# Two pairs of tiles of x loaded in 120 and 8 rows where three were loaded in 126 and 2, and 14 short transfers

### Which function is being tuned?

```python
idx_i, idx_j = np.triu_indices(F, k=1)          # F = 32, 496 pairs
vi = inputs[:, idx_i, :]                        # inputs: (2048, 32, 64) fp32
vj = inputs[:, idx_j, :]
vidots = jnp.einsum('bpd,pde->bpe', vi, W)      # W: (496, 64, 64) fp32
return vidots * vj                              # (2048, 496, 64), 260 MB
```

### What does the change do?

The first transfer of a cut pair has 120 rows and not 126, the second 8 and not 2, and pairs 4 and 6 are cut, not pairs 2, 4 and 6. Behind each cut pair a transfer of 9 rows of `words` follows. At its end, ScalarE issues 14 transfers of 2 to 15 rows, with 16 bytes times the number of rows in each row, into a tile that nothing reads, and waits for them.

```diff
-X_CUT = 126
-SHIFT = 5
+SKIPPED = 4
+PARTED = (4, 6)
+X_CUT = 120
+SHIFT = SKIPPED + 1
+RETURN = 16 + SHIFT - (SKIPPED + ROWS - X_CUT)
+CUTS = (SHIFT,) + (RETURN,) * len(PARTED) + (16 - SHIFT,)
+MARK = 4
...
 def x_rows(pair):
 
-    cuts = (0, X_CUT, ROWS) if pair % 2 == 0 else (0, ROWS)
+    cuts = (0, X_CUT, ROWS) if pair in PARTED else (0, ROWS)
     return list(zip(cuts, cuts[1:]))
...
-        words = sbuf("words", [16, 2, X_BATCH, D], fp32)
+        words = sbuf("words", [16, len(CUTS), X_BATCH, D], fp32)
+        marks = sbuf("marks", [16, MARK * 16 * 15 // 2], fp32)
...
+            for rows in range(2, 16):
+                at = MARK * rows * (rows - 1) // 2
+                nc.scalar.dma_start(marks[0:rows, at:at + MARK * rows], x[0, 0:rows, 0:MARK * rows]).then_inc(
+                    marks_loaded, 16)
+            act.wait_ge(marks_loaded, 16 * len(range(2, 16)))
...
-            load_words(SHIFT, 0)
+            n = 0
+            load_words(CUTS[n], n)
             for tile in range(X_BUFS, TILES, X_BATCH):
...
+                if tile // X_BATCH in PARTED:
+                    n += 1
+                    load_words(CUTS[n], n)
-            load_words(16 - SHIFT, 1)
-            for n in range(2):
+            load_words(CUTS[n + 1], n + 1)
+            for n in range(len(CUTS)):
                 pool.wait_ge(words_loaded[n], 16)
```

More of the change, by code:

```diff
@@ L136, in bilinear_kernel @@
         pair_loaded = [sem(f"pair_loaded{b}") for b in range(X_BUFS // X_BATCH)]
-        words_loaded = [sem(f"words_loaded{n}") for n in range(2)]
+        words_loaded = [sem(f"words_loaded{n}") for n in range(len(CUTS))]
+        marks_loaded = sem("marks_loaded")
         x_head_loaded = sem("x_head_loaded")
```

### What does the profiler show before the change?

The page is one execution under the profiler, slowest core; times in us unless marked ns, Lnnn a source line. Parts: engine busy times, 40 slices in busy tenths (PEclk is TensorE's granted clock), DMA queues, the critical chain, the costliest instruction groups (busy, mean ns, idle before and its releaser), DMA issues.

```text
span 672.5 us, 7566 instructions
## 1 busy us (share of the span) xinstructions
PE 580.3 (86%) x3136; PEld 318.1 (47%) x3136; DVE 596.2 (89%) x992; ACT 98.1 (15%) x97; POOL 8.2 (1%) x17
## 2 busy tenths in 40 slices
PE   4989997899988998899997999879997989999960
PEld 3554453545435454454544545354453644545430
DVE  1989998899989999799997999789997989999990
ACT  2111110111101111020111102111020111102000
POOL 0000000000000000000000000000000000000000
PEclk9999999999999999799998999989999899999995
DMA  8999999999999999999999999999999999999997
GB/s 348 433 431 435 431 420 428 427 439 430 422 433 428 431 437 418 415 434 432 430 419 432 430 430 436 403 435 430 430 424 424 431 434 424 437 429 430 428 436 333
DMA packets 13058, 285.44 MB, mean 424 GB/s; under 512 B 1616, under 2 KB 1632, under 8 KB 2144
## 3 DMA queue, kind: packets, MB, share of 16 engines
q1 hardware_dynamic: 11088, 272.37, 94.9%
q0 software_dynamic: 1936, 12.59, 4.5%
HBM read 24.91 MB, written 260.05 MB: 424 GB/s over the span
## 4 chain that ended last, share of the span: by engine, by line
DMA 68%; DVE 26%; PE 2%; issue 1%; ACT 0%; DVEq 0%
DMA y<-ring 68%; DVE ring L279 26%; PE psum L208 1%; DMA x_sb<-x 1%; PE psum L193 0%; ACT x_t L263 0%; ACT x_t L261 0%; ACT x_t L262 0%; DVEq L250 0%; DVEq L111 0%
## 5 line engine op out<-in xcount | busy, mean ns | idle before, releaser
L279 DVE TENSOR_TENSOR ring<-psum,x_sb 128x256 f32<-128x256 f32 (+14 forms) x992 | 596.2, 676 | 58.1 <-DMA y<-ring 43.4
L208 PE MATMUL psum<-w_sb,x_t 64*128 64x512 f32 (+7 forms) x2880 | 545.3, 497 | 63.0 <-DVE ring L279 46.8
L208 PEld LDWEIGHTS psum<-w_sb,x_t 64*128 64x128 f32 x2880 | 290.0, 190 | 300.4 <-DVE ring L279 234.1
L261 ACT COPY x_t<-psum 128x1024 f32<-128x1024 f32 x32 | 32.4, 1012 | 523.7 <-PE psum L193 523.7
L193 PEld LDWEIGHTS psum<-ident,x_sb 128*128 128x128 f32 x256 | 28.1, 143 | 31.8 <-DVE ring L279 25.4
L193 PE MATMUL psum<-ident,x_sb 128*128 128x128 f32 x256 | 35.8, 284 | 7.2 <-DMA x_sb<-x 5.5
L262 ACT COPY x_t<-psum 64x1024 f32<-64x1024 f32 x32 | 32.3, 1009 | 0.4
L263 ACT COPY x_t<-psum 64x1024 f32<-64x1024 f32 x32 | 32.1, 1004 | 0.4
L301 POOL DMA_DIRECT2D x_sb<-x x9 | 6.2, 691 | 489.7 <-DVE ring L279 489.7
L261 ACT ACT_TABLE_LOAD x1 | 1.3, 1283 | 0.7 <-PEq L318 0.7
L291 POOL DMA_DIRECT2D words<-x x2 | 1.3, 628 | 0.3 <-issue 0.3
## 6 DMA issues: line engine op xcount, KB each, us to landing
y<-ring SPq DMA_DIRECT2D x64, 3968.0 KB, 17.9
x_sb<-x POOLq DMA_DIRECT2D x3, 2048.0 KB, 30.0
x_sb<-x POOLq DMA_DIRECT2D x3, 2016.0 KB, 31.5
w_sb<-w SPq DMA_DIRECT2D x4, 1024.0 KB, 12.6
x_sb<-x SPq DMA_DIRECT2D x3, 1024.0 KB, 24.5
w_sb<-w SPq DMA_DIRECT2D x2, 1280.0 KB, 19.2
w_sb<-w SPq DMA_DIRECT2D x1, 768.0 KB, 7.7
x_sb<-x SPq DMA_DIRECT2D x1, 544.0 KB, 4.6
```

Of the source, the lines that this page charges most:

```text
L208: product = nc.tensor.matmul(in_psum(slot, lo, hi), x_t[rows, entry(LEFT[lo], h), :], w_sb[rows, col:col + (hi - lo) * D], start=True, sto ...
L261: nc.scalar.copy(x_t[:, same, :], turned)
L279: last = nc.vector.tensor_tensor(in_ring(at + lo - first, hi - lo), in_psum(n % SLOTS, lo, hi), right_factors(tile, lo, hi), ALU.mult)
```

### How fast was the old version?

| | |
|---|---|
| median of three runs | 675.35 us |
| profiled execution | 674.27 us, span 672.5 us |
| TensorE busy | 580.3 us (86%) |
| VectorE busy | 596.2 us (89%), idle 58.1 us, 43.4 of them for a store to land |
| DMA | 285.44 MB, mean 424 GB/s over the span |
| stores | 64 of 3968 KB, median 17.9 us from issue to landing |

### What happened to the run time?

The kernel needs nearly the same time, 0.43% more.

| | before | after |
|---|---|---|
| median | 675.49 us (674.98 to 676.06) | 678.22 us (677.81 to 678.61) |
| profiled execution | 674.27 us, span 672.5 us | 678.44 us, span 676.7 us |
| VectorE idle for a store to land | 43.4 us | 45.1 us |

The ratio is 1.0043, with a 95% interval of 1.0032 to 1.0053: the kernel became 2.7 us slower. The two profiled executions lie 4.2 us apart, because the one of before, at 674.27 us, is shorter than any timed execution of its kernel here (674.41 us and up).

What follows compares the result with a forecast made beforehand. Stores were taken to bound the kernel, landing when the slowest DMA engine finishes. From 675.35 us, plus 4.3 us for engine 4's seven rows, less overlap, it came to about 679; predicted 678.6 us, range 673.8 to 681.5.

Steps and rivals of the forecast that it cites:

- How the rows are dealt out: Cut x loads: 120 rows to 15 engines without 4, eight to engines 4 to 11; 34, 50 and 48 rows.
- What burdens engine 4: Instruction fetches, 0.39 MB in 24 packets, if all on engine 4, equal 24 rows and level its 27 with 51.
- The size of the step: Engine 4 gains seven rows of x, about 0.62 us each: 4.3 us on the path of every store.
- Engine 3: 21 rows more: Engine 3, spared before, gains 21 rows of x under the new cut, 13 us.
- One to three rows less on the other engines: The 14 other engines lose one to three rows of x each, 0.6 to 1.9 us.
- the way to the other side: Rival: fetches spread or overlapped, engines with 51 rows set the pace and lose rows: 674.0 us; chance of faster 0.27.
- The 14 short transfers: Added transfers carrying a few KB, counted at up to 0.5 us.

### Why was the prediction right in its time and wrong in its reason?

**What was measured.** The change made the kernel 2.7 us slower, 678.22 us after 675.49 us (ratio 1.0043, 1.0032 to 1.0053). The forecast was 678.6 us, slower at a chance of 0.50.

**The main cause.** One of the 16 DMA engines, called engine 4 here, needs longer for a stored packet than the others while TensorE works, which is most of the run, and with more rows of x it sets the pace of the stores. The cuts of x, in effect, spare it, and the change spares it less: of the rows that GpSimd loads it carries 34, where it carried 27. At the end of the changed kernel it works alone for 4.4 us while the other 15 are done. With the pair of tiles that the change leaves whole cut as well, so that engine 4 is back at 27 rows, the kernel took 675.39 us, against 675.13 us for the kernel before. With the old cut of 126 and 2 rows on two pairs only, so that engines 3 and 4 have 34 rows each, it took 678.25 us. With engine 3 left out in the place of 4, which puts 50 rows on engine 4 and 34 on engine 3, it took 685.51 us.

**How the rows are dealt out: right.** The prediction read from the code that 120 rows go to 15 engines and eight to the next eight, and gave engine 4 34 rows, engines 5 to 11 50 and the rest 48. The packet records show just these counts.

**What burdens engine 4: wrong.** The prediction laid the burden on 24 instruction fetches of 16 KB, because their 0.39 MB matched the 24 rows by which the engine had been spared. That was a coincidence of two numbers. In the packet records of the changed kernel, and of the kernel before with the short transfers added, engine 4 holds none of the 24; eight other engines hold three each. What engine 4 has is longer stored packets while TensorE works: over the run 1216.8 ns in the mean for 31744 bytes where the others take 1182.3 ns, 34.5 ns more, 17.7 us over its 512 packets. The two burdens are of like size (24 rows at 0.626 us are 15.0 us), so the wrong one gave the right sign: that the forecast came within 0.4 us of the measured time is in good part luck.

**The size of the step: 4.3 us forecast for seven rows, 2.7 us measured.** A row of a pair is two packets of 8192 bytes, and on engine 4 one took 314 ns, so a row is 0.63 us and seven are 4.4 us; this size was right. The sum put it on the path in full (675.35 + 4.3 = 679.65 us) and then took off about 1 us for overlap without a reason. What it lacked is that the stored packets of engine 4 do not keep their length. Their sum over the run was 625.2 us in the kernel before with the short transfers, 624.2 us with three pairs cut in 120 and 8 rows, and 623.0 us in the changed kernel: 2.2 and 1.2 us back. So 2.2 and 3.2 us are left of the 4.4, beside the 2.5 and 3.2 us by which the spans of these profiled executions differ from the changed kernel's (674.2, 673.5 and 676.7 us). Against the profiled execution of the kernel before itself only 0.7 us came back, and there the spans differ by 4.2 us.

Engine 4's records follow one another without a gap, so this says where the time went, not why. A likely reason, which no run here shows by itself, is slack: with 27 rows engine 4 is little behind the others or level with them (it ended 1.9 us and 1.1 us after the next engine in the first two of these, and 0.06 us before the last one in the kernel before itself), so that others set the pace some of the time. An engine with slack does show longer packets: the other engine with 27 rows in the kernel before, engine 3, also has no gap in its records, and its 512 stored packets took 616.3 us, 59 of them long ones, where engine 3 with 48 rows in the changed kernel took 606.5 us. The kernel with engine 3 left out points the same way: 16 rows more on engine 4 are 10.0 us and cost 7.3 us, and its last 205 stored packets on engine 4 took 1211.0 ns each, against 1218.0 ns in the changed kernel. Over 512 packets such a difference would be 3.6 us, an estimate from these two means.

**Engine 3: 21 rows more, and no cost.** The prediction counted 13 us more on it and asked who could bear that. Engine 3 could: its stored packets became 9.8 us shorter in all (616.3 to 606.5 us), in the changed kernel it was done 5.7 us before engine 4, and with three pairs cut it keeps its 48 rows in a kernel of 675.39 us.

**One to three rows less on the other engines: no gain.** This was the way to the other side, 674.0 us, if the instruction fetches were spread. They are spread, over eight of these engines, and in the profile of the kernel before one of those ended last, 0.06 us after engine 4. But their relief is worth nothing when engine 4 gets later by more: it then ended 4.4 us after the next engine. With engine 4 back at 27 rows and seven others relieved by three rows each the time was 675.39 us, no gain either; engine 4 was last there by 1.1 us.

**The 14 short transfers: up to 0.5 us forecast.** Alone in the kernel before they gave 675.46 us against 675.13 us, ratio 1.0007 (0.9998 to 1.0017), which isn't told apart from zero.

### What carries over to other kernels?

Where stores fill all 16 DMA engines, the kernel runs at the pace of the one that is last with its share, and a mean share of 1.00 (as from 250 to 350 us of the kernel before) hides it: look at the last microseconds in windows of one, and count the engines that still start packets. One engine alone (0.07) for several packets says that a few rows should be moved off it; short transfers of as many sizes tell which one it is, at a price too small to measure here. Two numbers that match, as the bytes of the fetches and of the spared rows did, are a reason to look for the packets themselves, not yet a cause.

### What did the runs show of the hardware that was not expected?

- Engine 4 was slow in its ordinary packets, not by a few long ones: 466 of its 512 stored packets took 1183 ns or more, while 95% of the others' took between 1171 and 1182 ns. Its loads of 8192 bytes took 313 ns in the median against 309 ns, so the stores suffer more (2.8% against 1.3%). The records show nothing else on it beside them.
- Engine 4 was slow while TensorE worked, and not in its pauses. After VectorE's last product in the changed kernel, 13 of its 14 stored packets took 1175 to 1184 ns, with the other engines still storing. The pauses of TensorE say it without telling chains apart: of the 98 stored packets of all engines that lie inside its five pauses of 2.5 us or more after 40 us, one took 1187 to 1260 ns; of all 7966 from 30 to 652.7 us it was 611, or 7.7%, where one engine in 16 is 6.25%. In the kernel before it is none of 124 against 7.4%. VectorE mostly pauses with TensorE, so which of them matters, and by what, stays open; so does whether another chip has the same slow engine, as no run was made to tell.
- The Trainium skill, page "DMA: Bandwidth & Descriptors", section "Latency and other measured facts", names engines 7 and 15 as usually slower in traces, with the fetching of descriptors for transfers issued by GpSimd as its best guess for the cause. In these traces engine 4 is the slow one, and it is slow in the stores that SyncE issues; the measurement decides.
- A 16 KB instruction fetch takes an engine 0.88 to 1.06 us in nearly all cases (one took 1.33 us), more than two packets of 8192 bytes at 0.31 us each. The 24 of them went three each to eight engines: in the kernel before, these eight ended 0 to 2.3 us before the end, and the six others with 51 rows 3.3 to 4.6 us before it. In the changed kernel all 15 ended 4.4 us or more before engine 4.
